# A graph network's relation loop: comparisons of eight tiles in one VectorE instruction each, in place of one per tile

### What is the reference?

```python
edge_index = jnp.stack([src, dst])
h = jnp.maximum(_layernorm(x, axis=-1), 0.0)
x = x + _L0_gnn_ref(h, L0_gnn_weight_r, src, dst, edge_type_8)
...
def _L0_gnn_ref(features, weight_r, src, dst, etype):
    N, D = features.shape
    c = 0.2
    deg = jax.ops.segment_sum(jnp.ones(dst.shape, dtype=features.dtype), dst, num_segments=N)
    hw = jnp.einsum('nd,rdf->rnf', features, weight_r)
    msg = hw[etype, src] / deg[dst][:, None]
    M = jax.ops.segment_sum(msg, dst, num_segments=N)
    updated = jax.nn.relu(c * features + (1.0 - c) * M)
    return jnp.where((deg > 0)[:, None], updated, features)
```

```python
deg = jax.ops.segment_sum(edge_weight, src, num_segments=n)
...
return jax.ops.segment_sum(w[:, None] * x[src], dst, num_segments=n)
```

### Which lines change?

The eight `tensor_scalar` instructions of each kind in a half become one `tensor_tensor` with the same comparison over the eight tiles. The per-edge column, until now a scalar operand of one value per partition, becomes a second tensor operand that is broadcast along the columns. `each_edge` makes that view.

```diff
+            def each_edge(columns, cols, width):
+                return columns[:, cols].unsqueeze(2).to_broadcast([P, H, width])
+
             def relation_step(it):
...
                     dve.wait_ge(keys_here[h], (it + 1) * 16)
-                    for u in range(H):
-                        col = bass.ds(it * (2 * H) + (h * H + u), 1)
-                        o = dve.tensor_scalar(eq[h][:, u, :], key_ring[h][:, u * P:(u + 1) * P], col_key[:, col], None,
-                                              ALU.is_equal)
-                    o.then_inc(keys_read, 1)
+                    dve.tensor_tensor(eq[h][:, :, :], key_ring[h][:, :].rearrange("p (u e) -> p u e", u=H),
+                                      each_edge(col_key, cols, P), ALU.is_equal).then_inc(keys_read, 1)
                     dve.wait_ge(hi_ready, it * 2 + h + 2)
                     for k in range(3):
                         o = dve.tensor_tensor(hi_parts[h][:, :, k * NB:(k + 1) * NB], onehot_hi[h],
                                               degree_parts[:, cols, k:k + 1].to_broadcast([P, H, NB]), ALU.mult)
                     o.then_inc(dups_read, 1)
-                    for u in range(H):
-                        col = bass.ds(it * (2 * H) + (h * H + u), 1)
-                        dve.tensor_scalar(onehot[h][:, u, :], iota_bf[:, :], col_local[:, col], None, ALU.is_equal)
-                        o = dve.tensor_scalar(onehot_lo[h][:, u, :], iota_bf[:, 0:P], col_lo[:, col], None, ALU.is_equal)
-                    o.then_inc(onehot_ready["rel"], 1)
+                    dve.tensor_tensor(onehot[h][:, :, :], iota_bf[:, :].unsqueeze(1).to_broadcast([P, H, 2 * P]),
+                                      each_edge(col_local, cols, 2 * P), ALU.is_equal)
+                    dve.tensor_tensor(onehot_lo[h][:, :, :], iota_bf[:, 0:P].unsqueeze(1).to_broadcast([P, H, P]),
+                                      each_edge(col_lo, cols, P), ALU.is_equal).then_inc(onehot_ready["rel"], 1)
```

### What did one profiled run look like?

How to read it: one execution, slowest core, us unless ns; L and a number is a source line. 1 busy time by engine, 2 the same in 40 slices (tenths; PEclk the granted TensorE clock), 3 DMA queues, 4 the chain that set the end, 5 groups by cost and what they waited for, 6 DMA issues and landing times.

```text
span 1948.5 us, 28486 instructions
## 1 busy us (share of the span) xinstructions
PE 1216.3 (62%) x7625; PEld 881.6 (45%) x7639; DVE 1091.7 (56%) x2805; ACT 234.7 (12%) x551; POOL 1225.9 (63%) x1329
## 2 busy tenths in 40 slices
PE   5454554555456267777767765999665005699777
PEld 3354454545455235445444444999631001344323
DVE  8767566665664646767767666777620000003698
ACT  3000000000000012322222221111100000001100
POOL 0677777777777877777777777777886776000000
PEclk8678778787776678888899886999787557899899
DMA  6645544554540122322233220000426007689697
GB/s 191 196 155 160 176 148 151 165 180 144 155 144 12 47 57 81 85 83 83 79 85 82 82 73 5 0 0 0 190 81 269 0 0 270 221 335 407 248 403 309
DMA packets 161014, 270.51 MB, mean 139 GB/s; under 512 B 51230, under 2 KB 107354, under 8 KB 157914
## 3 DMA queue, kind: packets, MB, share of 16 engines
q1 hardware_dynamic: 119338, 231.41, 33.3%
q0 software_dynamic: 38400, 37.91, 8.2%
q10 hardware_dynamic: 3248, 0.82, 0.2%
HBM read 213.61 MB, written 56.42 MB: 139 GB/s over the span
## 4 chain that ended last, share of the span: by engine, by line
POOL 34%; issue 21%; PE 21%; DMA 14%; DVE 8%; ACT 1%; POOLq 1%; SPq 0%; DVEq 0%; ACTq 0%
POOL pairs_by_src L791 19%; POOL rings L774 14%; PE acc L1047 8%; PE acc L1128 8%; DMA rings<-relation_rows,idx_ring 6%; DMA rings<-attention_rows,idx_ring 5%; DVE big L1972 2%; DMA rings<-lane_rows 2%; PE acc L1112 2%; DVE acc L1816 1%; DVE rings L1819 1%; DMA big<-pairs_by_src 1%; POOL fed_val L782 1%; PE acc L1053 1%; DMA pairs_by_src<-fed_val,fed_idx 0%
## 5 line engine op out<-in xcount | busy, mean ns | idle before, releaser
L1047 PE MATMUL acc<-rings 128*65 128x128 f32 x3328 | 464.5, 302 | 266.0 <-DMA rings<-relation_rows,idx_ring 234.0
L1047 PEld LDWEIGHTS acc<-rings 128*65 128x65 f32 x3328 | 406.7, 155 | 283.7 <-issue 272.2
L774 POOL DMA_INDIRECT rings<-relation_rows,idx_ring x416 | 413.6, 994 | 187.1 <-issue 123.2
L791 POOL DMA_INDIRECT pairs_by_src<-fed_val,fed_idx x416 | 425.3, 1022 | 132.0 <-issue 122.0
L774 POOL DMA_INDIRECT rings<-attention_rows,idx_ring x364 | 357.2, 981 | 116.2 <-issue 113.5
L1128 PE MATMUL acc<-big,attend_mem 128*64 128x512 f32 x700 | 172.6, 627 | 172.0 <-DMA big<-pairs_by_src 171.9
L1081 PE MATMUL acc<-Hn,rings 128*128 128x512 f32 (+2 forms) x416 | 171.6, 560 | 49.0 <-DVE stage_mem L1483 36.7
L1128 PEld LDWEIGHTS acc<-big,attend_mem 128*64 128x64 f32 x700 | 57.6, 143 | 264.8 <-DMA big<-pairs_by_src 182.9
L1618 DVE CAST rings<-acc 128x128 bf16<-128x128 f32 x4 | 1.2, 291 | 292.9 <-PE acc L1171 292.9
L1542 DVE TENSOR_SCALAR rings<-iota_bf,col_local,score 128x256 f32<-128x256 bf16 x416 | 141.4, 410 | 42.4 <-PE acc L1047 40.9
L1518 DVE TENSOR_SCALAR rings<-iota_bf,col_local 128x256 f32<-128x256 bf16 x416 | 153.5, 369 | 0.0
(11 more groups left out here) (302 smaller groups left out, 1300.7 us busy)
## 6 DMA issues: line engine op xcount, KB each, us to landing
big<-pairs_by_src SPq DMA_DIRECT2D x54, 2048.0 KB, 12.6
pairs_by_src<-zeros SPq DMA_DIRECT2D x24, 1792.0 KB
big<-key_rows SPq DMA_DIRECT2D x52, 512.0 KB, 4.3
rings<-local_rows SPq DMA_DIRECT2D x52, 256.0 KB, 3.4
big<-pairs_by_src SPq DMA_DIRECT2D x12, 1024.0 KB, 12.2
rings<-relation_rows,idx_ring POOLq DMA_INDIRECT x416
pairs_by_src<-fed_val,fed_idx POOLq DMA_INDIRECT x416
relation_rows<-big SPq DMA_DIRECT2D x5, 1280.0 KB, 9.6
```

The costliest lines, as they stand in the source:

```text
L774: pool.indirect_dma_start(ring[h][:, u, 0:width], None, table, bass.IndirectOffsetOnAxis(ap=idx_ring[h][:, u:u + 1], axis=0),).then_inc(ga ...
L791: pool.indirect_dma_start(pairs_by_src, bass.IndirectOffsetOnAxis(ap=fed_idx[:, h, u:u + 1], axis=0), fed_val[:, h, u:u + 1], None).then_i ...
L1047: m = pe.matmul(node_sums[:, bass.ds(at[u] * P + w * P, P)], rows[h][:, u, :], onehot[h][:, u, w * P:(w + 1) * P], start=False, stop=False ...
```

### What were the times without the change?

| | |
|---|---|
| time, median of three | 1946.92 us (1946.88 to 1950.49) |
| profiled execution | 1950.61 us, span 1948.5 us |
| TensorE matmul busy | 1216.3 us, 62% |
| VectorE (DVE) busy | 1091.7 us, 56%, 2805 instructions |
| GpSimd (POOL) busy | 1225.9 us, 63%, 1329 instructions |
| ScalarE (ACT) busy | 234.7 us, 12% |
| share of the chain that ended last | GpSimd 34%, issue 21%, TensorE 21%, DMA 14%, VectorE 8% |

### What happened to the run time?

Change in run time: +4.7%.

The kernel after takes 2038.82 us (median of 8, 2032.87 to 2042.2) against 1946.9 us before: ratio 1.047, 95% interval 1.0452 to 1.0488. It is 91.9 us slower. The forecast was 2,043 us.

The account below looks back on a forecast made before the run. GpSimd's back-to-back gathers were taken to bound the relation loop. Holds of 2.3 us per eight tiles, 52 times, make 120 us; less 22 us that go away, about +97 us: 2,043 us, range 1,985 to 2,080.

Parts of the forecast that it names:

- GpSimd bounds the loop: Relation loop: 416 gathers back to back, 413.6 us plus 123.2 us issue gaps, 537 us together; TensorE and VectorE wait.
- VectorE's own saving is worth nothing: VectorE's one-hots, 153.5 + 120.2 us, are off GpSimd's path, so making them a little shorter gains nothing.
- The new instructions take 1.2, 2.3 and 1.2 us: VectorE's three tensor_tensors per eight tiles, at 1.82 us per 1,600 elements: a little less than now.
- The big instruction: VectorE's 2.3 us tensor_tensor in the relation loop holds one gather per eight tiles for about 1.7 us.
- The key flags: VectorE's first 1.2 us tensor_tensor catches one gather nearly every time, for 0.6 us in the mean.
- The 128-column instruction right behind the big one: VectorE's last 1.2 us tensor_tensor per eight tiles holds up gathers little.
- 22 us of old holds go away: Today's VectorE instructions slow relation gathers from 0.94 to 0.994 us, 416 x 0.05 = 22 us, which the change removes.
- The reason given for the small waits: Relation loop: a gather comes every 1.25 us, so a 1.2 us instruction catches one nearly every time, 0.6 us mean.
- The freed gather slips through between them: Between VectorE's 2.3 us instruction and the last one behind it, the held gather gets through, so the last costs little.
- The rival: New VectorE instructions hold no gathers; all fall to 0.94 us, time 1,925 us; faster by over 0.2% was given 0.11.

### Why was the prediction right?

The main cause is that each of the three new VectorE instructions reads two inputs from SBUF, and an indirect DMA that GpSimd begins under such an instruction is held until it ends (each held gather ended 0.82 us after the instruction). GpSimd issues the 416 relation gathers back to back and bounds the loop, so every hold is paid in full: the mean gather went from 994 to 1,216 ns, 92.2 us in all, and the kernel became 91.9 us slower. With the three instructions unchanged in length and number but their compared columns read from PSUM, the kernel took 1926.13 us and the mean gather 944 ns; with the same copies and waits but the columns in SBUF, 2030.89 us and 1,199 ns.

The change of the gathers' total busy time explains the time of every variant:

| variant | gathers' busy us less 413.6 | measured us less before |
|---|---|---|
| the change | +92.2 | +91.9 |
| columns in PSUM | -20.9 | -21.3 |
| control, columns in SBUF | +85.2 | +83.5 |
| only the 256-column one-hots batched | +65.7 | +64.6 |
| only the 128-column one-hots batched | -9.1 | -5.1 |
| one-hots in groups of four tiles | +76.6 | +76.3 |
| two SBUF inputs, tile by tile | +146.1 | +144.5 |

Point by point:

- GpSimd bounds the loop, and VectorE's own saving is worth nothing: right. VectorE's busy time fell by 37.6 us while the kernel became 91.9 us slower. The Trainium skill, "SBUF — State Buffer", section "Who interferes with whom", says that two SBUF inputs contend with a GpSimd instruction that reads SBUF, and that one SBUF input outside the two-port modes does not. By that rule the traces agree: 1.73 us of hold under the 256-column instruction with two SBUF inputs, none with one (415 of 416 gathers at 0.94 or 0.95 us). The same section infers that descriptor generation goes free of a tensor_tensor. Here the instruction that issues the gather, and that reads its offsets from SBUF, was held for 1.73 us; no run tells whether the reading or the descriptors waited.
- The new instructions take 1.2, 2.3 and 1.2 us: right (1.22, 2.28, 1.22).
- The big instruction, the one-hots of 256 columns, holds one gather in eight for about 1.7 us: right (52 gathers, 1.73 us). The key flags (the comparison of keys) hold one for 0.6 us: slightly too much (46 of 52 times, 0.50 us). The 128-column instruction right behind the big one holds none: right (0 gathers). Together 113.1 us where 120 were forecast.
- 22 us of old holds go away: right in size (20.5 us by the count of gathers; with every hold gone the kernel gained 21.3 us). The product given for it, 416 x 0.05, is 20.8; 22 to 23 comes out of 413.6 - 416 x 0.94.
- The reason given for the small waits was too simple. The means assumed that gathers begin at any point of an instruction. They do not: VectorE starts a half when TensorE has finished one, and that follows the landing of a gather, so gathers keep a few fixed places. When the 128-column one-hots alone were batched, the same reasoning gave 26 to 31 us of loss, and the run came 5.1 us under the kernel before, because under 28 of the 52 instructions of 1.21 us the gather began 0.7 us or more into it, and under 18 it began within 0.02 us of the start and was not held. The key flags show the same: 22.9 us in the change, 16.7 us in the control, 35.6 us in the run with groups of four. In the change itself it was safe that the largest term would come, as an instruction of 2.28 us is longer than the 1.25 us from one gather to the next: it caught one 52 times of 52. Its size owed something to luck. 44 of the 52 gathers began 0.38 to 0.40 us into it; an estimate with the start anywhere in 1.25 us gives 2.28 + 0.82 - 0.94 - 0.63 = 1.53 us, 10 us less over 52 times.
- "The freed gather slips through between them" holds for long instructions, and not for a row of short ones: tile by tile, with 0.41 and 0.28 us instructions, a gather was held to the end of the row in 49 of the 52 rows, the longest for 3.9 us.
- The rival, that gathers would not be held and the time would be 1,925 us, was refuted for the change, and its number was met once the second SBUF input was taken away (1926.13 us).

### What carries over to other kernels?

Where GpSimd issues indirect DMAs back to back and bounds a stage, look at the operands of what VectorE does beside it before merging or splitting instructions: a tensor_tensor with both inputs in SBUF stops the issue, one with one input in PSUM does not. Look at tensor_scalars too: some held an indirect DMA with a single SBUF tensor (below). A small broadcast operand is cheaply copied to PSUM: three copies of eight columns for each eight tiles turned a loss of 4.7% into a gain of 1.0%. Fewer instructions on an engine that is not the bottleneck were worth nothing by themselves here, and the mean of a hold should be worked out from where the gathers start in the timeline, not from chance.

### What did the runs show of the hardware that was not expected?

- Short instructions with two SBUF inputs, 16 in a row, kept a gather out to the end of the row (4.81 us against 0.94), although the same held gather is let in between a 2.28 us and a 1.21 us instruction, and between 1.21 and 0.68 us ones. Eight key-flag instructions in a row let it in after 0.13 us on average, though seven gathers that began about 0.73 us into such a row were kept out to its end (1.77 us). What makes the difference was not found.
- A gather that begins together with the instruction is sometimes held and sometimes not: within 0.02 us of the start of the 1.21 us instruction, 18 went free (0.94 us), while with the 256-column one-hots alone batched one that began 0.02 us before the instruction took 3.11 us. What decides it was not found.
- A second SBUF input is not the only way to hold an indirect DMA. In the kernel before, a scatter that began under two tensor_scalars in a row, each of one SBUF tensor of 3,200 columns and a column of one value per partition, took 3.23 us. VectorE, then GpSimd:

```profile
1418.41 3.75 DVE L1606 TENSOR_SCALAR stage_mem<-rings,ext_node_f 128x3200 bf16<-128x3200 f32 x2
```

```profile
1419.06 3.23 POOL L791 DMA_INDIRECT pairs_by_src<-fed_val,fed_idx  x1 [0.30 <-issue]
```

- The small holds of the relation gathers in the kernel before (18.6 us under the 256-column tensor_scalars, gathers of mostly 1.05 to 1.08 or 1.23 us) appeared only while tensor_scalars of 256 columns to 32-bit and of 128 columns to 16-bit took turns. With the 256-column ones in a row of eight and the 128-column one-hots batched, 90 gathers under the former lost 0.3 us in all; with the 128-column ones in a row of eight and the 256-column ones batched, 52 gathers under the former lost nothing. Why taking turns matters stays open.
